# Last normalisation and router split by batch, with Newton inverse roots, woven into the end of an attention stage

### Which function is being tuned?

```python
x = x + ga * _L1_attn_ref(h, Wq, Wk, Wv, Wo, rel_emb)      # 16 heads, softmax with position bias
h = _layernorm(x, axis=-1) * (1 + cb) + sb                 # (x - mean) / sqrt(var + 1e-5)
x = x + gb * _L1_ffn_ref(h, wi, bi, wo, bo, lora_A, lora_B, gate_w, gate_b)

def _L1_ffn_ref(hidden_states, ...):                       # E = 8 experts, R = 16, TOP_K = 2
    logits = jnp.einsum('bsd,ed->bse', hidden_states, gate_w) + gate_b
    scores = jax.nn.softmax(logits, axis=-1)
    top_v, top_i = jax.lax.top_k(scores, TOP_K)
    val_sum = top_v.sum(axis=-1)
    for e in range(E):
        count = (top_i == e).sum(axis=-1)
        inter = hidden @ wi.T + bi + (hidden @ lora_A[e].T) @ lora_B[e].T
        out = out + (count * val_sum)[..., None] * (relu(inter) @ wo.T + bo)
```

### Which lines change?

- Batch 0's statistics, normalised rows, row turns, hT, router and the split of the weights move into the last attention slots; batch 1's move between quarters 0 and 1 of the feed-forward. The router works on 8 row tiles at a time, in a second set of buffers.
- ScalarE's square root and the VectorE correction after it become an inverse root from an integer first guess and three Newton steps, on GpSimd for batch 0 and on VectorE for batch 1.
- `base(0)` and `low(0)` stand between the last values on TensorE; the filler matmuls of the last norm, of its logits and of the first masks go.
- The output of a quarter (`write_out`) is cut in two, `y_out` (frees the bank) and `y_added`.

```diff
 GpSimd
+            def inverse_roots(some):
+                var, half, y, t = st[:, 2, some], st[:, 3, some], st[:, 5, some], st[:, 4, some]
+                link(pool.tensor_scalar(y.bitcast(I32), var.bitcast(I32), -0.5, 1597463007.0, ALU.mult, ALU.add))
+                link(pool.tensor_scalar(half, var, -0.5, None, ALU.mult))
+                for k in range(3):
+                    link(pool.tensor_tensor(t, y, y, ALU.mult))
+                    link(pool.tensor_tensor(t, t, half, ALU.mult))
+                    link(pool.tensor_scalar(t, t, 1.5, None, ALU.add))
+                    ins = pool.tensor_tensor(y, y, t, ALU.mult)
...
             for n in range(-2, TILES + 4):
                 pool_slot(pool, n)
+                if n == TILES - 4:
+                    pool.wait_ge(ev("var_ready"), batches_until(3, 0))
+                    inverse_roots(tiles(0))
+                if n == TILES - 2:
+                    split_weights()
+                if n == TILES - 1:
+                    split_rows(0)
+                if n == TILES + 1:
+                    split_rows(1)
+            for k in range(2, 4):
+                split_rows(k)
 ScalarE
-                if n == TILES - 1:
-                    norm_roots(3, (0,))
+            act_turned(act, TILES - 1)
             norm_out(3, (0,))
-            norm_roots(3, (1,))
-            norm_out(3, (1,))
+            act_turned_half(act, TILES - 1)
+            act_ctx(act, GROUPS - 2)
...
+            router_exp(2, tiles(0))
+            low_out(0)
+            act_ctx(act, GROUPS - 1)
+            relu_out(0, 0)
+            relu_out(0, 1)
+            low_out(1)
+            relu_out(1, 0)
+            norm_out(3, (1,))
+            relu_out(1, 1)
+            router_exp(3, tiles(1))
 VectorE
-                if n == TILES - 1:
-                    norm_stats(3, (0,))
-                    norm_rows(3, (0,))
-            norm_stats(3, (1,))
-            norm_rows(3, (1,))
-            router_probs(1)
...
+            for n in range(TILES + 4):
+                dve_slot(dve, n)
+                if n == TILES - 5:
+                    dve.wait_ge(ev("x_added"), GROUPS - 4)
+                    for t in range(4):
+                        dve.bn_stats(bst[:, t, :], x[:, t, :])
+                if n == TILES - 4:
+                    for t in range(4, TB):
+                        ins = dve.bn_stats(bst[:, t, :], x[:, t, :])
+                    link(ins)
+                    norm_variance(3, 0)
+                if n == TILES - 3:
+                    dve.wait_ge(ev("inverse_ready"), 1)
+                    rows_out(tiles(0))
+                if n == TILES - 1:
+                    router_shift(2, tiles(0), router_logits(SC[1], TB))
+                if n == TILES + 1:
+                    router_probs(2, tiles(0))
+                    router_choices(tiles(0))
+                    spread(0)
+                if n == TILES + 2:
+                    low_masked(0)
+            spread(1)
+            hidden_sums(0)
+            norm_stats(3, (1,))
+            dve.wait_ge(ev("var_ready"), batches_until(3, 1))
+            low_masked(1)
+            y_out(0)
+            inverse_roots(tiles(1))
+            rows_out(tiles(1))
+            hidden_sums(1)
+            router_shift(3, tiles(1), router_logits(MI, TB))
+            y_added(0)
+            router_probs(3, tiles(1))
+            router_choices(tiles(1))
+            spread(2)
+            y_out(1)
+            low_masked(2)
...
 TensorE
-            for n in range(1, TILES + 3):
+            for n in range(1, TILES - 1):
                 pe_slot(pe, n)
-            for b in range(B):
-                norm(3, (b,))
-
-                pe.wait_ge(ev("x_added"), GROUPS)
-                logits(1, C_GW, (b,))
+            turn_rows(3, 0)
+            turn_rows(3, 1)
+            pe_slot(pe, TILES - 1)
...
+            router_logits(0, SC[1])
+            pe_slot(pe, TILES)
+            pe.wait_ge(ev("ffn_w_split"), 2)
+            base(0)
+            pe.wait_ge(ev("woB_out"), GROUPS - 1)
+            low(0)
+            pe_slot(pe, TILES + 1)
+            masks(0)
+            pe.wait_ge(ev("low_split"), 1)
+            pe_slot(pe, TILES + 2)
+            lora(0, 0)
+            lora(0, 1)
+            pe.wait_ge(ev("woB_out"), GROUPS)
+            low(1)
+            masks(1)
+            pe.wait_ge(ev("woA_out"), GROUPS)
+            y_rows(0)
+            base(1)
+            lora(1, 0)
+            pe.wait_ge(ev("low_split"), 2)
+            turn_rows(3, 2)
+            pe.wait_ge(ev("y_out"), 1)
+            turn_rows(3, 3)
+            lora(1, 1)
+            router_logits(1, MI)
+            y_rows(1)
+            base(2)
...
```

More of the change, by code:

```diff
@@ L18 @@
 U32 = mybir.dt.uint32
+I32 = mybir.dt.int32
 ALU = mybir.AluOpType
@@ L167, in build @@
         rt = V1[:, 1, 1:7, :].rearrange("p a (t e) -> p a t e", e=E)
+        routers = (rt, V1[:, 0, 1:7, :].rearrange("p a (t e) -> p a t e", e=E))
         causal = V1[:, 1, 7, :]
@@ L270, in rows_bank @@
         def rows_bank(n, k):
-            return (CX, MI)[k - 2][:, :] if n == 2 and k >= 2 else four_sc[k]
+            if n >= 2 and k >= 2:
+                return (CX if (n == 2) == (k == 2) else MI)[:, :]
+            return four_sc[k]
         def chunk_bank(u, c):
@@ L491, in act_exp, with act_ctx @@
                            scale=-1.0, accum_out=rsum[:, hd, n % 8:n % 8 + 1]).then_inc(ev("exp_done"), 1)
+        def act_ctx(act, g):
+            act.wait_ge(ev("pv_done"), 2 * g + 2)
+            if g >= 4:
+                act.wait_ge(ev("woA_full"), g - 3)
+                act.wait_ge(ev("woB_full"), g - 3)
+            act.copy(ctxs[:, g % 4, :], CX[:, 0:2 * P]).then_inc(ev("ctx_out"), 1)
         def act_slot(act, n):
@@ L509, in act_slot @@
             if n >= 3 and n % 2 == 1:
[L510 to L515, removed]
+                act_ctx(act, (n - 3) // 2)
         def dve_biased(dve, n, hd):
@@ L703, in _, with split_weights, split_rows @@
                                         bass.IndirectOffsetOnAxis(ap=slot_g[:, t:t + 1], axis=0)).then_inc(ev("gathered%d" % (t // 4)), 16)
[L705 to L714, removed]
+            def inverse_roots(some):
[7 more added lines that the diff above has]
+                    ins = pool.tensor_tensor(y, y, t, ALU.mult)
+                    if k < 2:
+                        link(ins)
+                ins.then_inc(ev("inverse_ready"), 1)
+            def split_weights():
+                pool.wait_ge(ev("wT_ready"), 4)
+                for w, at in enumerate((WI, LB)):
+                    full = wT[:, at:at + FC, :].rearrange("p c d -> p (c d)")
+                    link(pool.tensor_copy(w_parts[:, w, 0, :], full))
+                    pool.tensor_tensor(w_parts[:, w, 1, :], full, w_parts[:, w, 0, :].bitcast(F32),
+                                       ALU.subtract).then_inc(ev("ffn_w_split"), 1)
+            def split_rows(k):
                 pool.wait_ge(ev("hT_ready"), 12 + k + 1)
@@ L719, in _ @@
                                    ALU.subtract).then_inc(ev("ffn_h_split"), 1)
+            for n in range(-2, TILES + 4):
+                pool_slot(pool, n)
+                if n == TILES - 4:
[9 more added lines that the diff above has]
+                split_rows(k)
         @block.scalar
@@ L807, in _ @@
             norm_roots(2, (1,))
-            for n in range(-2, TILES + 2):
+            for n in range(-2, TILES - 1):
                 act_slot(act, n)
@@ L811, in _, with router_exp, low_out @@
                     norm_out(2, (1,))
-                if n == TILES - 1:
-                    norm_roots(3, (0,))
+            act_turned(act, TILES - 1)
             norm_out(3, (0,))
-            norm_roots(3, (1,))
-            norm_out(3, (1,))
-            act.wait_ge(ev("logits_shifted"), 2)
-            act.activation(rt[:, 1, :, :], rt[:, 0, :, :], ACT.Exp).then_inc(ev("router_exp"), 1)
-            for k in range(4):
+            act_turned_half(act, TILES - 1)
+            act_ctx(act, GROUPS - 2)
+            def router_exp(step, some):
+                act.wait_ge(ev("logits_shifted"), step)
+                act.activation(routers[1][:, 1, some, :], routers[1][:, 0, some, :], ACT.Exp).then_inc(ev("router_exp"), 1)
+            def low_out(k):
                 act.wait_ge(ev("low_full"), k + 1)
@@ L823, in _, with relu_out @@
                 act.copy(lowrank[:, 0, :], MI[:, :]).then_inc(ev("low_ready"), 1)
[L824 to L831, removed]
+            def relu_out(k, j):
+                for c in range(FC):
+                    n = k * 8 + j * FC + c
+                    act.wait_ge(ev("inter_full"), n + 1)
+                    if k >= 1 and j == 0 and c == 0:
+                        act.wait_ge(ev("y_full"), k)
+                    act.activation(act_r[:, j, c, :], four_sc[n % 4], ACT.Relu,
+                                   bias=cols[:, C_BI + c:C_BI + c + 1]).then_inc(ev("relu_out"), 1)
```

(151 more changed lines are left out.)

### What does the profiler show before the change?

How to read it: one execution, slowest core, us unless ns; L and a number is a source line. 1 busy time by engine, 2 the same in 40 slices (tenths; PEclk the granted TensorE clock), 3 DMA queues, 4 the chain that set the end, 5 groups by cost and what they waited for, 6 DMA issues and landing times. The chain is left out here.

```text
span 1006.1 us, 25473 instructions
## 1 busy us (share of the span) xinstructions
PE 910.8 (91%) x10278; PEld 674.7 (67%) x10278; DVE 601.5 (60%) x1350; ACT 648.6 (64%) x1104; POOL 268.3 (27%) x314
## 2 busy tenths in 40 slices
PE   7888439658999999999999999999999999997897
PEld 6466327525767777677776777767777776765686
DVE  6377501186666666666665666666666666655665
ACT  2533204237787787778778877878787787782343
POOL 1100540241242332423234142231423324113200
PEclk9999769978999999999999999999999999997999
DMA  8301231110002002000100200200020020000000
GB/s 257 124 1 46 121 97 32 51 32 1 2 2 88 2 2 88 2 3 14 76 3 1 88 2 2 88 1 3 2 88 2 2 38 3 2 2 1 1 22 22
DMA packets 27128, 35.49 MB, mean 35 GB/s; under 512 B 6042, under 2 KB 21716, under 8 KB 26836
## 3 DMA queue, kind: packets, MB, share of 16 engines
q1 hardware_dynamic: 25988, 31.76, 9.5%
q0 software_dynamic: 1024, 2.10, 0.7%
HBM read 28.48 MB, written 5.37 MB: 34 GB/s over the span
## 5 line engine op out<-in xcount | busy, mean ns | idle before, releaser
L526 DVE CUSTOM_DVE_ANT_0 soft<-SC,strips 128x1024 f32<-128x1024 f32 x256 | 303.3, 1222 | 80.2 <-PE SC L371 80.1
L490 ACT ACTIVATE soft<-soft,nmax 128x1024 f32<-128x1024 f32 x256 | 294.1, 1150 | 2.8 <-DVE nmax L526 2.8
L407 PE MATMUL CX<-PTs,V 128*64 128x256 f32 x2048 | 246.5, 383 | 5.1 <-DVE wo_out L543 4.1
L371 PE MATMUL SC<-qk 64*128 64x512 f32 x1536 | 212.0, 408 | 7.3 <-DVE nmax L526 6.5
L475 ACT COPY PTs<-PT 128x1024 f32<-128x1024 f32 x128 | 129.6, 1012 | 136.6 <-PE PT L390 136.6
L407 PEld LDWEIGHTS CX<-PTs,V 128*64 128x64 f32 x2048 | 143.6, 138 | 97.8 <-issue 36.5
L390 PEld LDWEIGHTS PT<-ident,soft 64*128 64x128 f32 x4096 | 158.9, 139 | 69.7 <-issue 31.2
L534 DVE COPY PTs<-PT 128x512 f32<-128x512 f32 x128 | 88.5, 692 | 165.2 <-PE PT L390 165.1
L390 PE MATMUL PT<-ident,soft 64*128 64x64 f32 x4096 | 176.2, 226 | 3.7 <-ACT PTs L482 2.1
L371 PEld LDWEIGHTS SC<-qk 64*128 64x128 f32 x1536 | 137.5, 188 | 32.1 <-issue 4.7
L567 POOL TENSOR_TENSOR x<-x,wo_out 128x256 f32<-128x256 f32 x64 | 47.1, 737 | 238.2 <-DVE wo_out L543 238.2
(11 more groups left out here) (227 smaller groups left out, 1008.3 us busy)
## 6 DMA issues: line engine op xcount, KB each, us to landing
strips<-bias_vec SPq DMA_DIRECT2D x8, 1920.0 KB, 7.0
arena<-in_L_ffn_w SPq DMA_DIRECT2D x1, 2048.0 KB, 10.2
slots_in<-arena SPq DMA_DIRECT2D x1, 1536.0 KB, 9.1
arena<-slots_in SPq DMA_DIRECT2D x8, 192.0 KB, 3.8
slots_out<-arena SPq DMA_DIRECT2D x8, 192.0 KB, 2.0
x<-in_L_attn_x SPq DMA_DIRECT2D x2, 512.0 KB, 4.8
out<-x SPq DMA_DIRECT2D x4, 256.0 KB, 2.3
arena<-in_L_wmod SPq DMA_DIRECT2D x2, 384.0 KB, 5.6
```

The costliest lines, as they stand in the source:

```text
L371: ins = pe.matmul(SC[hd][:, k * CK:(k + 1) * CK], qk[u % 2][mine, qp, i * P:(i + 1) * P], qk[u % 2][mine, kp, k * CK:(k + 1) * CK], start= ...
L407: ins = pe.matmul(CX[hd * DK:(hd + 1) * DK, 0:2 * P], V1[:, vb, t, hd * DK:(hd + 1) * DK], PTs[:, g % 2, hd, t, :], start=(t == 0), stop=( ...
L490: act.activation(soft[:, n % RING, hd, :], soft[:, n % RING, hd, :], ACT.Exp, bias=nmax[:, j:j + 1], scale=-1.0, accum_out=rsum[:, hd, n % ...
L526: dve.tensor_tensor_reduce(soft[:, n % RING, hd, :], SC[hd][:, :], strips[:, u // B % 2, hd, i * P:i * P + S], 1.0, 3.4e38, ALU.add, ALU.m ...
```

### How long did it take before?

| what | value |
|---|---|
| time, median of 3 runs | 1013.9 us (1012.56 to 1017.54) |
| time of the profiled execution | 1007.98 us |
| its span | 1006.1 us |
| TensorE matmul busy | 910.8 us (91%) |
| VectorE busy | 601.5 us (60%) |
| ScalarE busy | 648.6 us (64%) |
| GpSimd busy | 268.3 us (27%) |

### What was expected?

It took the seam as bound by a serial VectorE chain with no engine full, and the feed-forward by TensorE. Gaining 24 us and giving back 7 nets 17 us: 997 us, range 990 to 1004.

### Did it help?

Run time went down by 1.5%.

The changed kernel takes 999.3 us (median of 4 runs, 998.31 to 1003.77) against 1015.7 us before (median of 4 runs): a ratio of 0.985 with a 95% interval of 0.981 to 0.988, so 11.8 to 19.3 us less.

What follows compares the result with a forecast made beforehand.

Steps and rivals of the forecast that it cites:

- Batch 0's norm and router beside the attention bring the first masked product 24 us forward, some 3 us of waits included: Seam after the attention: first masked low-rank product starts near 925 instead of 948.90, 24 us earlier, allowing about 3 us of waits.
- the sum had 22: From tile 126's turn to the first masked product: about 19 us of useful TensorE work plus about 3 us of waits.
- Batch 1's norm and router cost the quarters 7 us: Quarters 0 and 1: about 13 us more VectorE work gives back 7 us of TensorE waits, row turns and logits included.
- From the last quarter's products on nothing changes: End of the feed-forward: from the last quarter's products at 989.89 on, no change in time.
- GpSimd's small operations and batch 1's router could hold VectorE and TensorE until all is given back: Last slots and quarters 1 and 2: all 24 us and 6 more given back, 1020 us; slower given 0.04.
- The sum of 17 us: Whole kernel: 24 us gained in the seam minus 7 us given back in the quarters, net 17 us faster.

### Why was the prediction right, and where a step was off?

The main cause: the feed-forward's first masked product no longer waits for a serial chain of norm and router. It comes 29.62 us after the scores of the attention's last tile instead of 52.07 (this stretch is called the seam), 22.45 us earlier. The feed-forward's quarters, where batch 1's chain now runs, give 8.9 us of that back, 8.7 of them in the second, called quarter 1: 13.6 us less in the traces. The measured medians differ by 16.4 us, with an interval of 11.8 to 19.3 that holds the 13.6; the stages ahead differ by several microseconds from one execution to the next, and no trace shows a gain there that the change could have made.

What shows it: with batch 0's norm and router put back behind the attention, and the rest of the change kept (but for the weaving named below, worth 0.6 us), the kernel took 1015.8 us, no less than before (ratio 0.998, 0.996 to 1.001). With only batch 1's norm and router logits put back ahead of the first masked product it took 1013.4 us (0.998, 0.995 to 1.000). Either way TensorE stood idle for 8.69 or 9.95 us before one batch's rows, the granted clock fell to 0.50 there, and the seam was 15.3 or 15.7 us longer than with both, though still 7.1 or 6.7 us shorter than before. In these two kernels the longer quarters (by 7.3 and 6.1 us against before) took that back. Of the 6.1 us, 3.35 are waits in and behind quarter 1 that, by the traces, come from its changed order, which that run kept: the quarters of before have neither; so what the early batch alone would bring with the old order isn't shown. With this order, the full gain needs both halves.

What did not carry it: the Newton roots (an inverse square root by multiplications in place of ScalarE's square root) alone, without any move, took 1017.9 us (1.001, 0.999 to 1.004). The first base and low-rank product put back behind the last values cost 0.6 us in the trace. Their weaving is a detail beside the early norm.

Point by point:

- "Batch 0's norm and router beside the attention bring the first masked product 24 us forward, some 3 us of waits included": the mechanism was right, the size 1.5 us too large: 22.45. From the turn of tile 126 to that product it took 22.44 us where the sum had 22; but the turn itself came 7.18 us after the last scores instead of 6.26. VectorE's maximum over those scores began 1.1 us later, behind 1.7 us of statistics, and with batch 0's norm put back behind the attention the turn came after 6.26 us again. Batch 0's eight rows took 5.91 us, with GpSimd splitting the weights at the same time. With the splits moved behind the rows they took 3.08 us and the seam was 1.13 us shorter.
- "Batch 1's norm and router cost the quarters 7 us": the place was right, the term too small by 1.9 us; it measured 8.9. Two of its parts were not as counted. The sum had row turns, logits and waits, but no fall of the clock: ahead of quarter 1's output products lie 1.84 us of 8-column logits and 1.29 us of idling, after which the granted clock was 0.50 to 0.71 for nearly 4 us and those products took 5.44 us where they otherwise take 3.8. And quarter 2's masks did not wait for batch 1's choices; the wait of 1.85 us came behind the masks, from their new place after the output products, and stayed when batch 1's router logits stood ahead of the first masked product. The idling came with VectorE's hidden sums, 4.21 us beside GpSimd's split of batch 1's hT and 2.73 us without; that GpSimd is the cause there is argued from the trace.
- "From the last quarter's products on nothing changes": right, 16.4 and 16.3 us.
- "GpSimd's small operations and batch 1's router could hold VectorE and TensorE until all is given back": only a little of it happened. GpSimd's 14 linked operations took 4.1 us and ended 0.06 us after VectorE came free for the rows; its splits stretched the rows, as above, for 1.13 us of the seam; and quarter 2, right behind batch 1's router, took 13.67 us against 13.56 before.
- The sum of 17 us was a little more than the 13.6 us of the traces and close to the 16.4 us of the medians; 997 us was forecast, 999.3 measured. That closeness is partly luck: both terms missed, by 1.5 and 1.9 us, and 2.8 us of the 16.4 stand in no stage that the traces tell apart.

On the clock: where the granted clock fell to 0.50, it did so in or right behind a stretch with TensorE idle or nearly so, and it came back to 1.00 while TensorE worked. Before, the 5 us with 1.83 us of matmuls show 0.70 and the next 5, with 4.50 us of them, still 0.50; after, every window of the seam shows 1.00. A value between, such as 0.83 in the 10 us of quarter 1's output products, is a mean over both levels: its windows of 1 us show 0.59, 0.50, 0.50, 0.71 and then 1.00. That agrees with the Trainium skill, "TensorE: Matmul & The Clock Gate", section "What's actually happening": the clock has two levels, 1.2 and 2.4 GHz, and activity is what lifts it.

### What carries over to other kernels?

Where a stage ends in a serial chain over several small engines, look for the part of the data that is complete early, and order the next stage so that its first piece needs only that part; then move the rest of the chain behind that piece. Test both halves together, since each alone may only trade one exposed chain for another, as it did here. When counting what the deferred chain costs, add the clock that TensorE loses in the new waits, and look at what GpSimd does while VectorE runs the chain.

### What did the runs show of the hardware that was not expected?

VectorE's small operations don't merely slow down beside GpSimd, they can wait until a running GpSimd instruction ends. In the run with the Newton roots alone, an operation on 8 elements that takes 0.17 us took 1.27, 0.52 and 1.11 us when it began inside a GpSimd instruction, and ended within 0.04 us of it. A serial chain of such operations is what suffers most: eleven took 5.9 us instead of 2.2. The changed kernel has the same on batch 0's rows, 5.91 us against 2.15 us for batch 1's with GpSimd idle, and on quarter 1's hidden sums, 4.21 us against 2.73. The Trainium skill has a rule for this on the page "SBUF — State Buffer", section "SBUF: two separate sides": VectorE and GpSimd share one pair of ports under an exclusive lock, taken for a whole instruction by whichever starts first, where VectorE's operation runs in a two-port mode, or has two inputs in SBUF and GpSimd's reads SBUF too. The traces agree, by those numbers; which mode the operations with one tensor input ran in, no run here shows.
